# Linear attention in a four-layer image network: images overlapped, one divisor per head, projection folded into the head matrices

### What does this kernel compute?

```python
qkv = _conv2d(x, w_qkv)
agg = _conv2d(qkv, w_dw, groups=3 * td, pad=SCALE // 2)      # td = 256
agg = _conv2d(agg, w_pw, groups=3 * HEADS)
ms = jnp.concatenate([qkv, agg], axis=1)
ms = ms.reshape(B, -1, 3 * DIM, H * W).transpose(0, 1, 3, 2)
q, k, v = jnp.split(ms, 3, axis=-1)
q = jax.nn.relu(q)
k = jax.nn.relu(k)
v = jnp.pad(v, ((0, 0), (0, 0), (0, 0), (0, 1)), constant_values=1.0)
kv = jnp.einsum('bgnd,bgne->bgde', k, v)
out = jnp.einsum('bgnd,bgde->bgne', q, kv)
out = out[..., :-1] / (out[..., -1:] + EPS)
out = out.transpose(0, 1, 3, 2).reshape(B, -1, H, W)
return _conv2d(out, w_proj)
...
x = x + _L2_conv_ref(_ln_c(x), ...)
t = _to_tokens(x)
t = t + _L2_ffn_ref(_ln_t(t), ...)       # _ln_t: LayerNorm over the 64 channels
```

### What does the change do?

Linear attention is no longer a loop over images: it is written out, and the second part of image b - 1 is woven between the tiles of image b on every engine, with four PSUM banks given out in that order. The divisor is computed once per head: `key_sums` spreads the key sums of 64 heads over 64 columns, both halves of the pixels share one 128 x 512 tile, and one reciprocal serves them. `spread_w`, a matrix of ones and zeros, copies each head's inverse to its 8 channels, and the queries are multiplied by it. The head matrices are transposed and multiplied with the projection (`out_w`), so one product of the weighted queries gives the projected result. LayerNorm for the experts runs per image inside the same order, and the separate one is left out. Cut to its core, with the placing of images, taps and tiles left out:

```diff
@@ -650,7 +650,7 @@
 def image_experts(k, c, w, layer, norm_after=True):
 
     name, of = f"moe{layer}", f"L{layer}_ffn_"
-    if layer < 3:
+    if layer < 2:
         layer_norm(k, f"{name}_norm", k.state, k.normed, LN_EPS)
...
-        heads = k.sbuf(ctx, f"{name}_heads", [P, 2, LIN_BLOCKS, P])
+        raw_queries = k.sbuf(ctx, f"{name}_raw_queries", [P, 2, 2, N])
+        queries = k.sbuf(ctx, f"{name}_queries", [P, 2, N])
+        heads = k.sbuf(ctx, f"{name}_heads", [P, blocks, P])
+        key_sums = k.sbuf(ctx, f"{name}_key_sums", [P, blocks, C])
+        out_w = k.sbuf(ctx, f"{name}_out_w", [P, blocks, C])
         eps = k.sbuf(ctx, f"{name}_eps", [P, 1])
-        divisor = k.sbuf(ctx, f"{name}_divisor", [P, 2, HALF])
-
-        mixed = queries
+        divisor = k.sbuf(ctx, f"{name}_divisor", [P, HALF])
+        result = divisor
+        squares = k.sbuf(ctx, f"{name}_squares", [P, TILES, C])
+        mean, var, dev, inverse = (k.sbuf(ctx, f"{name}_{n}", [P, TILES]) for n in ("mean", "var", "dev", "inverse"))
...
-        proj_ps = image_ps[0:C, :]
-        back_ps = work[:, 0, :].rearrange("p (t c) -> p t c", c=C)
+        divisor_ps = k.psum(ctx, f"{name}_divisor_ps", [P, HALF])
+        result_ps = k.psum(ctx, f"{name}_result_ps", [P, HALF])
...
+        in_turn("points0", 0, 2)
+        for b in range(B + 1):
+            for what, count, of in (("points1", 2, b), ("tile0", 2, b), ("heads", 1, b - 1), ("queries", 4, b - 1),
+                                    ("tile1", 2, b), ("fold", 1, b - 1), ("points2", 2, b), ("tile2", 2, b),
+                                    ("tile3", 2, b), ("spread0", 4, b - 1), ("tile4", 2, b), ("spread1", 4, b - 1),
+                                    ("tile5", 2, b), ("tile6", 2, b), ("back", 1, b - 1), ("tile7", 2, b),
+                                    ("points0", 2, b + 1), ("keys", 2, b), ("sums", 2, b)):
+                if 0 <= of < B:
+                    in_turn(what, of, count)
...
+            def turn_heads(b):
+                pe.wait_ge(*masked.at(2 * (b + 1)))
+                to = fill("heads", b, 0, heads_taken.at(b + 1))
+                for blk in range(blocks):
+                    last = nc.tensor.transpose(to[:, blk * P:blk * P + P], heads[:, blk, :], c["ident"][:])
+                last.then_inc(heads_turned.sem, 1)
+
+            def more_queries(b):
+                for n in range(4):
+                    i = 1 + n // 2
+                    pe.wait_ge(*summed.at(BY_VECTOR * b + i + 1))
+                    nc.tensor.matmul(fill("queries", b, n, q_taken.at(4 * b + n + 1)), group[:, VECTOR_CHUNKS[i], :],
+                                     depthwise[:, i, halves[n % 2]], start=True, stop=True).then_inc(q_ready.sem, 1)
+
+            def fold(b):
+                pe.wait_ge(*heads_taken.at(b + 1))
+                to = fill("fold", b, 0, folded_taken.at(b + 1))
+                for blk in range(blocks):
+                    last = nc.tensor.matmul(to[:, blk * C:blk * C + C], heads[:, blk, :], proj[:, blk, :],
+                                            start=True, stop=True)
+                last.then_inc(folded.sem, 1)
+
+            def divide(b):
+                pe.wait_ge(*q_taken.at(4 * (b + 1)))
+                if b >= 1:
+                    pe.wait_ge(*divisor_taken.at(b))
+                for half in range(2):
+                    for blk in range(blocks):
+                        last = nc.tensor.matmul(divisor_ps[half * C:half * C + C, :], key_sums[:, blk, :],
+                                                query(b, blk, half), start=(blk == 0), stop=(blk == blocks - 1))
+                last.then_inc(divisor_ready.sem, 1)
+
+            def spread(b, of):
+                pe.wait_ge(*inverted.at(b + 1))
+                for n in of:
                     blk, half = divmod(n, 2)
+                    nc.tensor.matmul(fill(f"spread{n // 4}", b, n % 4, weighted.at(spreads * b + n + 1)), spread_w[half * C:half * C + C, blk, :],
+                                     divisor[half * C:half * C + C, :],
+                                     start=True, stop=True).then_inc(spread_ready.sem, 1)
+
+            def project(b, of):
+                for n in of:
                     blk, half = divmod(n, 2)
+                    if n == 0:
+                        pe.wait_ge(*folded_taken.at(b + 1))
+                        if b >= 1:
+                            pe.wait_ge(*result_taken.at(b))
+                    pe.wait_ge(*weighted.at(spreads * b + n + 1))
+                    last = nc.tensor.matmul(result_ps[half * C:half * C + C, :], out_w[:, blk, :], query(b, blk, half),
+                                            start=(blk == 0), stop=(blk == blocks - 1))
+                if of[-1] == spreads - 1:
+                    last.then_inc(result_ready.sem, 1)
+
+            def give_back(b):
+                pe.wait_ge(*result_taken.at(b + 1))
+                to = fill("back", b, 0, added.at(b + 1))
+                for j in range(TILES // 2):
+                    last = nc.tensor.transpose(to[:, j * P:j * P + P], result[:, j * P:j * P + P], c["ident"][:])
+                last.then_inc(returned.sem, 1)
...
+            for b in range(B + 1):
+                live, past = b < B, b >= 1
+                if live:
+                    points(b, 1)
+                    tile(b, 0)
+                if past:
+                    turn_heads(b - 1)
+                    more_queries(b - 1)
+                if live:
+                    tile(b, 1)
+                if past:
+                    fold(b - 1)
+                    divide(b - 1)
+                if live:
+                    points(b, 2)
+                    tile(b, 2)
+                    tile(b, 3)
+                if past:
+                    spread(b - 1, range(0, 4))
+                if live:
+                    tile(b, 4)
+                if past:
+                    spread(b - 1, range(4, 8))
+                    project(b - 1, range(0, 4))
+                if live:
+                    tile(b, 5)
+                if past:
+                    project(b - 1, range(4, 8))
+                if b + 1 < B:
+                    turn(b + 1)
+                if live:
+                    tile(b, 6)
+                if past:
+                    give_back(b - 1)
+                if live:
+                    tile(b, 7)
+                if b + 1 < B:
+                    points(b + 1, 0)
+                if live:
+                    more_keys(b)
+                    sum_heads(b)
...
+            for b in range(B + 2):
+                live, past = b < B, 1 <= b <= B
+                if live:
+                    points(b, 1)
+                    tile(b, 0)
+                if past:
+                    act.wait_ge(*heads_turned.at(b))
+                    nc.scalar.activation(heads[:].rearrange("p a b -> p (a b)"), bank("heads", b - 1),
+                                         ACT.Copy).then_inc(heads_taken.sem, 1)
+                    more_queries(b - 1)
+                if live:
+                    tile(b, 1)
+                if past:
+                    act.wait_ge(*folded.at(b))
+                    nc.scalar.activation(out_w[:].rearrange("p a b -> p (a b)"), bank("fold", b - 1)[:, 0:blocks * C],
+                                         ACT.Copy).then_inc(folded_taken.sem, 1)
+                    act.wait_ge(*divisor_ready.at(b))
+                    nc.scalar.activation(divisor[:], divisor_ps[:], ACT.Identity,
+                                         bias=eps[:, 0:1]).then_inc(divisor_taken.sem, 1)
+                if b >= 2:
+                    act.wait_ge(*variance.at(b - 1))
+                    nc.scalar.activation(dev[:], var[:], ACT.Sqrt).then_inc(deviation.sem, 1)
+                if live:
+                    points(b, 2)
+                    tile(b, 2)
+                    tile(b, 3)
+                if live:
+                    tile(b, 4)
+                    tile(b, 5)
+                if past:
+                    act.wait_ge(*result_ready.at(b))
+                    nc.scalar.activation(result[:], result_ps[:], ACT.Copy).then_inc(result_taken.sem, 1)
+                if live:
+                    tile(b, 6)
+                    tile(b, 7)
+                if b + 1 < B:
+                    place(b + 1, [pad])
+                    points(b + 1, 0)
+                if live:
+                    more_keys(b)
+                if b + 1 < B:
+                    place(b + 1, [copy for copy in range(copies) if copy != pad])
+                if past:
+                    act.wait_ge(*centred.at(b))
+                    nc.scalar.activation(squares[:], k.normed[:, tiles(b - 1), :], ACT.Square).then_inc(squared.sem, 1)
...
+            def mask_heads(b):
+                for n in range(2):
+                    dve.wait_ge(*sums_ready.at(2 * b + n + 1))
+                    if b >= 1 and n == 0:
+                        dve.wait_ge(*heads_turned.at(b))
```

(247 more changed lines are left out.)

136 lines of the change are left out of this document (41 added, 95 removed).

### What did one profiled run look like?

One profiled execution on the slowest core, in us unless ns is written; L12 is line 12 of the kernel. 1 busy time (PEld: TensorE's weight loads), 2 busy tenths in 40 slices (PEclk: granted clock), 3 DMA queues, 4 the chain that ended last, 5 costly groups with the idle time before them and its releaser, 6 DMA issues. The chain is left out here.

```text
span 18544.5 us, 188107 instructions
## 1 busy us (share of the span) xinstructions
PE 13684.8 (74%) x59492; PEld 8420.2 (45%) x59492; DVE 12216.1 (66%) x14819; ACT 4799.3 (26%) x7494; POOL 10355.8 (56%) x10838
## 2 busy tenths in 40 slices
PE   5787767776777677777667776777677757888877
PEld 3455444543544354445444544544354424444432
DVE  2235775677467756765775577467756777888885
ACT  2422222222222222222222222222222223222235
POOL 0037776777677777777776777677767751000012
PEclk9877776777687677767776777677667768998988
DMA  1012332233223222322332233223322320000000
GB/s 37 19 27 68 84 93 58 69 88 89 54 73 92 77 59 75 95 65 65 81 95 58 69 86 90 54 73 91 84 55 77 91 66 6 0 0 0 0 5 16
DMA packets 791787, 1106.77 MB, mean 60 GB/s; under 512 B 479936, under 2 KB 587553, under 8 KB 789997
## 3 DMA queue, kind: packets, MB, share of 16 engines
q0 software_dynamic: 440320, 864.71, 17.7%
q1 hardware_dynamic: 350536, 230.80, 5.4%
HBM read 1047.77 MB, written 49.00 MB: 59 GB/s over the span
## 5 line engine op out<-in xcount | busy, mean ns | idle before, releaser
L1153 POOL DMA_INDIRECT def_patches<-def2a_table,def_index x3136 | 2989.1, 953 | 1139.4 <-issue 925.9
L1153 POOL DMA_INDIRECT def_patches<-def2b_table,def_index x3136 | 2974.8, 949 | 1004.5 <-issue 938.9
L1799 DVE TENSOR_TENSOR def_patches<-def_patches,def_sums_ps 128x1344 f32<-128x1344 f32 (+3 forms) x1408 | 1975.2, 1403 | 2358.0 <-DMA def_patches<-def1b_table,def_index 756.6
L1295 PE MATMUL pre_ps<-pre_work,attn_value 128*32 128x128 f32 x18432 | 3263.3, 336 | 0.0
L1801 DVE TENSOR_REDUCE def_sums_ps<-def_patches 128x336 f32<-128x1344 f32 (+3 forms) x1408 | 3094.7, 2198 | 48.6
L1295 PEld LDWEIGHTS pre_ps<-pre_work,attn_value 128*32 128x32 f32 x18432 | 2273.4, 135 | 780.5 <-issue 563.6
L1540 ACT ACTIVATE pre_work<-pre_ps 128x512 f32<-128x512 f32 x2304 | 1375.6, 597 | 4335.0 <-PE pre_ps L1285 4312.1
L1285 PE MATMUL pre_ps<-ident,pre_work 128*128 128x128 f32 x9216 | 2033.7, 360 | 557.0 <-ACT pre_work L1533 528.8
L1459 PE MATMUL def_wide_ps<-def_off_w,def_image 128*128 128x98 f32 (+4 forms) x12640 | 2301.8, 318 | 3.6 <-ACT def_image L1593 3.6
L1272 PE MATMUL pre_ps<-attn_turned 64*128 64x512 bf16 x2304 | 867.8, 464 | 1832.8 <-DVE attn_low L1706 1598.2
L1706 DVE CUSTOM_DVE_ANT_0 pre_logits<-pre_ps,attn_bias 128x1024 f32<-128x1024 f32 x1152 | 1410.6, 1224 | 1189.1 <-PE pre_ps L1272 749.2
(11 more groups left out here) (314 smaller groups left out, 14255.3 us busy)
## 6 DMA issues: line engine op xcount, KB each, us to landing
attn_bias<-bias_windows SPq DMA_DIRECT2D x576, 240.0 KB
def_patches<-def2a_table,def_index POOLq DMA_INDIRECT x3136
def_patches<-def2b_table,def_index POOLq DMA_INDIRECT x3136
def_patches<-def1a_table,def_index POOLq DMA_INDIRECT x1600
def_patches<-def1b_table,def_index POOLq DMA_INDIRECT x1600
def_patches<-def0a_table,def_index POOLq DMA_INDIRECT x576
def_patches<-def0b_table,def_index POOLq DMA_INDIRECT x576
def_stage<-mid_normed SPq DMA_DIRECT2D x34, 256.0 KB
```

Of the source, the lines that this page charges most:

```text
L1153: nc.gpsimd.indirect_dma_start(patches[:, n % BUFFERS, (t - first) * s.patch:(t - first + 1) * s.patch], None, v.table[:], bass.IndirectOf ...
L1295: last = nc.tensor.matmul(back[lane:lane + LANE, t * P:t * P + P], value[:, at, h, :], probs_t[:, i % 2, at * P:at * P + P], start=(at == ...
L1799: step.then(v_.tensor_tensor(corners, corners, over(shares, one), ALU.mult))
```

### What were the times without the change?

| | us |
|---|---|
| median of three runs | 18567.21 |
| profiled execution | 18547.02 |
| its span | 18544.5 |
| busy in the span: TensorE, VectorE, GpSimd, ScalarE | 13684.8, 12216.1, 10355.8, 4799.3 |
| stretch from 16390 to 17120 us (inside linear attention) | 730 |
| busy in it: TensorE, VectorE, ScalarE, GpSimd | 655.41, 631.17, 151.85, 5.85 |

### Faster or slower?

The kernel now needs 2.7% less time.

The changed kernel took 18068.62 us (18033.35 to 18074.63, four runs) against 18570.3 us before: a ratio of 0.9725, with a 95% interval of 0.9709 to 0.9742, or 502 us less.

The account below looks back on a forecast made before the run. TensorE was taken to bound linear attention: 119 us plus 5 of handovers, a 124 us period. Fifteen periods save about 353 us net, the normalization 39, together 392, so 18175 us, between 18095 and 18285.

Parts of the forecast that it names:

- the busier engine's sum: Linear attention: with tail beside the next image's convolutions, TensorE's 119 us bounds the period, against about 111 for VectorE.
- the term of 22 us: TensorE in linear attention: 24 products of 512 columns for divisor, spread and projection make 22 us an image.
- The price of 0.92 us for one: TensorE in linear attention: a 512-column product was taken as two passes of 0.46 us each.
- The other terms: TensorE per image: eight tiles 77 us, ten other products 9, sums, keys and transposes 11, plus 5 of handovers.
- handovers: Linear attention period: 5 us added to TensorE's 119 for tile seven, image copy and next points.
- the drain: Ends of linear attention: drain and a first image of their own give a few us back, 360 becoming about 353.
- The normalization: Separate normalization ahead of the experts, three or four sweeps of about 9 us, goes into VectorE's slack: 39 us saved.
- The rival: Linear attention: clock at 0.6 makes TensorE's 119 us 198, time about 19280 us; given little, slower by over 0.2% 0.03.

### Why was the prediction right in kind and wrong in one term?

The main cause of the 502 us is that the time from one image to the next in linear attention, the period, fell from 147.8 to 118.0 us. Two things bring that about: less work in an image's second part (one reciprocal instead of eight, projection folded in), and the overlap of that part with the next image. With the images run one after the other but all else as changed, the period was 133.1 us. Of these 14.7 us less, 12.0 are the shorter second part and 3.8 come from beginning the next image before the addition to the state; about 1 us goes to the normalization. The overlap is worth another 15.1, from 133.1 to 118.0. The split depends on the order in which the two are taken. With some 23 us of reciprocals put back beside the overlap the period was 136.5 us, since VectorE, busy 107.7 us of each 118.0, had only about 10 us idle; so taken first, the overlap is worth 11.3 us, and the fewer reciprocals then 18.5. Part of the overlap's share may be the clock: over whole periods it was granted at 0.91 both before and with the images one after the other, and at 0.97 with the overlap. That part was not separated.

- That the period becomes the busier engine's sum, and that this is TensorE's, was right. TensorE is busy 716.64 us of a stretch of 730. More work for TensorE alone (16 products an image made single) raised the mean period by 3.4 us, while taking VectorE's normalization away left it at 117.9.
- The step that failed is the term of 22 us, in TensorE's sum, for the 24 products of 512 columns (divisor, spread and projection). They took 14.3 us: 5.35 for the divisor, 5.2 for the two groups of spread products, 3.74 for the two groups of the projection. The price of 0.92 us for one had come from products that fill the array. The new ones use 64 rows or 64 columns of it, with the two halves of the pixels on different sides, and many run two at a time. With the divisor's and the projection's weights padded to 128 columns, the two together took 14.2 us instead of 9.1, and the first eight passes of the projection 3.63 instead of 1.87. Narrowness alone does not do it: four passes of 64 columns without a partner took 1.77 us, as much as eight in pairs. The spread products were in no run made single, so that their 5.2 us come from pairs as well is not shown.
- The right price stood in the trace of the kernel before. The experts' second product there has the same form, 64 columns on alternating sides, and eight of its passes took 1.87 us at the full clock:

```profile
15265.62 1.94 PE L527 MATMUL moe_mixed_ps<-moe_act_out,moe_w_weighted 128*64 128x512 f32 x8
15267.49 3.70 PE L514 MATMUL moe_hid<-moe_tokens,moe_w_now 65*128 65x512 f32 x8
```

- The other terms add up as forecast in the image from 16417.11 to 16533.49 us, in part by luck. The eight tiles took 76.6 us (77 forecast), ten other products 9.6 (9), sums, keys and transposes 13.6 (11), and the waits 2.2 (5 for handovers): two misses of nearly 3 us cancel. The sum is 116.4 where 124 stood; the mean is 118.0 since eight of the fourteen periods have the longer dip of the clock.
- Six us less in each of fourteen periods are 84 of the 110 us by which the prediction was too small in its gain. The first image (214.3 us from its first transpose to its addition) and the drain (37.7) took 43 us less than two images before, where the forecast left about 20: another 23. The normalization gave less than forecast, and about 6 us lie outside the stage, which was not taken apart.
- The rival, a lower granted clock for a TensorE that is nearly always busy, did not come: in a stretch of 730 us inside the stage the clock rose from 0.90 to 0.97.
- The normalization was forecast at 39 us. Put back as a stage of its own it made linear attention and normalization together 31 us longer. The last image's part of it still stands behind the drain: 8.2 us pass there from the last addition to the sum over tokens, against 42.5 with the separate stage.

The Trainium skill, in "TensorE: Matmul & The Clock Gate", Part 3, "Packing small matmuls — row/col tiling", says that products whose outputs start at different column strips of the array, or whose operands start at different row strips, run at the same time in it. For the column strips these traces agree: 1.87 us for eight passes of 64 columns, on alternating sides, against 3.63 us with the weights padded to fill the array. For the row strips, which the spread products use, no run here shows it apart.

### What carries over to other kernels?

When stages are overlapped, add up each engine's work for one period and look for the largest sum; remove work from the engine that would come next (here seven of eight reciprocals), or the overlap stops there. Price a product by the rows and columns that it uses, from a row of the same form if the trace has one: two that use 64 columns and lie on different sides can cost what one does. A step that is moved into the slack of an engine that does not bound is free, but its last turn is not.

### What was not expected of the hardware?

In the divisor's products three passes of the second half of the pixels started before later passes of the first half, although the program has all eight passes of the first half in front (a product shows as two passes). The records after 16578 us, from the timeline of TensorE in the changed kernel, show the two streams side by side; in each pair the first row is the first half's:

```profile
16578.17 0.59 PE L2416 MATMUL lin_divisor_ps<-lin_queries,lin_key_sums 128*64 128x512 f32 x1
16578.18 0.64 PE L2416 MATMUL lin_divisor_ps<-lin_raw_queries,lin_key_sums 128*64 128x512 f32 x1
16578.60 0.59 PE L2416 MATMUL lin_divisor_ps<-lin_queries,lin_key_sums 128*64 128x512 f32 x1
16578.66 0.59 PE L2416 MATMUL lin_divisor_ps<-lin_raw_queries,lin_key_sums 128*64 128x512 f32 x1
```

The granted clock dips at the image boundary: in the changed kernel at every one, for a shorter or a longer time, and in the kernel with padded weights at some not at all. TensorE waits there 1.54 us for ScalarE to place the next image, and its key products then run at the lower level (0.50, or 1.2 GHz) or at the full one. Two boundaries of the kernel with padded weights, by stretch (TensorE, weight loads, VectorE, ScalarE, GpSimd, granted clock):

```profile
16418.00:16422.50 4.50, 3.87 (x17) 3.49 (x16) 1.37 (x2) 1.79 (x4) 0.00 (x0) 0.50 0.00 0
...
16541.30:16544.00 2.70, 2.15 (x17) 1.86 (x16) 2.17 (x3) 1.72 (x5) 0.00 (x0) 1.00 0.00 0
```

Periods of that kernel lie between 119.7 (no dip) and 124.2 us, those of the changed kernel at about 116.4 (six of fourteen) or 119.3. Why the clock falls at one boundary and not at the next stays open; no run here took the wait away.
